# Two phases and the last sums of a sparse second layer joined into one phase, with two adds per batch on GpSimd

### Which function is being tuned?

```python
x = x + xattn0(layernorm(x), ctx)        # 16 heads
x = x + ffn0(layernorm(x))               # 64 experts, 8 chosen
# second layer, per batch:
attn = softmax(q.T @ k * scale, axis=1)  # 256 x 256 over features
x = x + attn_out                         # einsum('bde,bse->bsd', attn, v)
scores = softmax(layernorm(x) @ router.T + expert_bias)
top_w, top_idx = top_k(scores, 4); top_w /= sum(top_w)
out = down(silu(x_n @ gate) * (x_n @ up))   # per chosen expert
x = x + sum(out[top_idx] * top_w)
```

### What was edited?

The features phase, the tiles phase and the last sums become one phase. Features go one batch per step, with steps overlapping by one batch; the two widest adds of a batch's 8 rows stay on the vector engine and the two narrow ones (256 wide, the second brings in x) go to GpSimd. The second layer routes like the first: each token's extended row, with expert weights and targets in it, is scattered straight into its experts' lists in DRAM. Unused rows of a tile are cleared by an indirect write, tiles are loaded from the lists by ScalarE's queue, and outputs carry their weight. Constants of the phase load at the end of the phase before. The core of the diff:

```diff
     def dve_choose(self, dve, link, b):
-        nc = self.nc
+        nc, E = self.nc, self.layer.experts
+        logits = self.logits[:, 0:E]
         dve.wait_ge(self.scored, b + 1)
-        nc.vector.tensor_copy(self.logits[:], self.ps_logits).then_inc(self.logits_read, 1)
+        if b >= 1:
+            dve.wait_ge(self.expo_ready, b)
+        if self.gate_bias is None:
+            nc.vector.tensor_copy(logits, self.ps_logits).then_inc(self.logits_read, 1)
+        else:
+            nc.vector.tensor_tensor(logits, self.ps_logits, self.gate_bias[:], ALU.add).then_inc(self.logits_read, 1)
         dve.wait_ge(self.logits_read, b + 1)
-        link(nc.vector.max(self.best[:], self.logits[:]))
+        link(nc.vector.max(self.best[:], logits))
         nc.vector.tensor_scalar(self.minus_top[:], self.best[:, 0:1], -1.0, None, ALU.mult).then_inc(self.top_known, 1)
-        link(nc.vector.match_replace(self.taken[:], self.best[:], self.logits[:], LOWEST))
-        nc.vector.tensor_scalar(self.held.mask[:, b, :], self.taken[:], LOWEST, None, ALU.is_le).then_inc(self.mask_ready, 1)
+        if self.spare:
+            link(nc.vector.tensor_copy(self.picks[:, 0:self.layer.chosen], self.best[:, 0:self.layer.chosen]))
+        link(nc.vector.match_replace(self.taken[:], self.picks[:], self.logits[:], LOWEST))
+        nc.vector.tensor_scalar(self.held.mask[:, b, :], self.taken[:, 0:E], LOWEST, None, ALU.is_le).then_inc(self.mask_ready, 1)
...
+        if self.spare:
+            link(self.nc.vector.scalar_tensor_tensor(self.junk[:], self.expo[:], 1.0, self.held.mask[:, b, :], ALU.mult, ALU.mult,
+                                                     accum_out=self.total[:]))
         self.nc.vector.reciprocal(self.share[:], self.total[:]).then_inc(self.share_ready, 1)
...
+    def dve_roots(self, link, step, which):
+        nc, n = self.nc, step % 2
+        half, full, work = self.half[:, which], self.full[:, which], self.work[:, which]
+        root, shift = self.root[:, n, which], self.shift[:, n, which]
+        mean, variance = self.mean_var[:, which, 0], self.mean_var[:, which, 1]
+        link.free(nc.vector.tensor_scalar(half, variance, EPS, -0.5, ALU.add, ALU.mult))
+        link(nc.vector.tensor_scalar(full, variance, EPS, None, ALU.add))
+        link(nc.vector.tensor_scalar(root.bitcast(I32), full.bitcast(I32), -0.5, float(0x5F3759DF), ALU.mult, ALU.add))
+        for _ in range(NEWTON):
+            link(nc.vector.tensor_tensor(work, root, root, ALU.mult))
+            link(nc.vector.tensor_tensor(work, work, half, ALU.mult))
+            link(nc.vector.scalar_tensor_tensor(root, work, 1.5, root, ALU.add, ALU.mult))
+        nc.vector.scalar_tensor_tensor(shift, mean, -1.0, root, ALU.mult, ALU.mult).then_inc(self.ready, 1)
...
+def second_phase(nc, consts, x_all, inputs, rows_dram, listed_dram, rows_out, experts, out_dram):
...
         @block.sync
         def _(sp):
+            for b in range(B):
+                sp.dma_start(rows[b][:], by_batch[b]).then_inc(rows_loaded[b], 16)
             last = groups(sp)
+            for u in range(U):
+                experts.load(sp, 0, u)
             with sp.Fori(1, last + 1) as i:
                 for u in range(U):
                     sp.wait_ge(down_done, i * U + u - U + 1)
+                    sp.sem_inc(sp_parted, 1)
                     experts.load(sp, i, u)
+            for u in range(U):
+                sp.wait_ge(stored[u], last * 16 + 16)
+                sp.sem_inc(sp_parted, 1)
+            for b in range(B):
+                sp.dma_start(rows[b][:, 0:layer.chosen, :], out_by_batch[b]).then_inc(last_loaded[b], 16)
...
         @block.gpsimd
         def _(pool):
+            nc.gpsimd.memset(empty[:], SKIP_FLOAT).then_inc(empty_set, 1)
+            link = Link(pool, link_g)
+            for b in range(-2, B):
+                if b + 2 < B:
+                    pool.wait_ge(quartered, b + 3)
+                    two = rows[b + 2]
+                    link(nc.gpsimd.tensor_tensor(two[:, 0, :], two[:, 0, :], two[:, 1, :], ALU.add))
+                    nc.gpsimd.tensor_tensor(two[:, 0, :], two[:, 0, :], x_all[:, b + 2, :], ALU.add).then_inc(added, 1)
+                if b >= 0:
+                    for k in range(layer.chosen):
+                        routing.pool_scatter(pool, b, k)
             last = groups(pool)
...
+            def pick_index(i, u):
+                c = pool.value_load(experts.tile_column[0:1, bass.ds(i * U + u, 1)], min_val=0, max_val=layer.columns + 2 * U - 1)
+                nc.gpsimd.tensor_copy(index[u][:], experts.clear_rows[:, bass.ds(c, 1)]).then_inc(index_ready, 1)
+            def clear(i, u):
+                pool.wait_ge(index_ready, i * U + u + 1)
+                pool.sem_inc(parted, 1)
+                to = bass.IndirectOffsetOnAxis(ap=index[u][:], axis=0)
+                nc.gpsimd.indirect_dma_start(listed_dram, to, empty[:], None, bounds_check=E * TOKENS + 2 * U * P - 1,
+                                             oob_is_err=False).then_inc(cleared[u], 16)
             def scatter(i, u):
                 to = bass.IndirectOffsetOnAxis(ap=target[u][:], axis=0)
...
+                    pool.wait_ge(cleared[u], i * 16 + 16)
+                    pool.sem_inc(parted, 1)
+                    pick_index(i + 1, u)
+                    pool.wait_ge(out_kept, i * U + u - U + 1)
+                    pool.sem_inc(parted, 1)
+                    scatter(i - 1, u)
+                    clear(i + 1, u)
+            for u in range(U):
+                pool.wait_ge(out_kept, last * U + u + 1)
+                pool.sem_inc(parted, 1)
+                scatter(last, u)
...
         @block.tensor
         def _(pe):
+            def score(b):
+                if b == 0:
+                    inputs.wait(pe)
+                pe.wait_ge(normed, b + 1)
+                if b >= 1:
+                    pe.wait_ge(expo_ready, b)
+                for c in range(2):
+                    op = nc.tensor.matmul(ps_scores[:, c, :], inputs.keys[:, b, c * P:(c + 1) * P], x_norm[b % 2][:], start=True, stop=True)
+                op.then_inc(scored, 1)
+            def bring_x(b):
+                pe.wait_ge(added, b + 1)
+                if b >= 2:
+                    pe.wait_ge(x_kept, b - 1)
+                nc.tensor.matmul(ps_x[b % 2], consts.identity[:], rows[b][:, 0, :], start=True, stop=True)
+            def attend(b):
+                pe.wait_ge(vals_ready, b + 1)
+                for c in range(2):
+                    op = nc.tensor.matmul(ps_x[b % 2], vals_shared[b % 2][:, c, :], expo[b % 2][:, c, :], start=False, stop=c == 1,
+                                          skip_group_check=True)
+                op.then_inc(attended, 1)
+            for t in STEPS:
+                if 0 <= t < B:
+                    score(t)
+                    bring_x(t)
+                if 1 <= t <= B:
+                    routing.pe_turn(pe, t - 1)
+                    routing.pe_score(pe, t - 1)
+                if 0 <= t < B:
+                    attend(t)
+                if 1 <= t <= B:
+                    routing.pe_rank(pe, t - 1)
+            plan.pe_count(pe)
+            plan.pe_rows(pe)
...
         @block.scalar
         def _(act):
+            for t in STEPS:
+                if t >= 2:
+                    routing.act_weights(act, t - 2)
+                if 0 <= t < B:
+                    act.wait_ge(top_known, t + 1)
+                    if t >= 2:
+                        act.wait_ge(attended, t - 1)
+                    for c in range(2):
+                        op = nc.scalar.activation(expo[t % 2][:, c, :], ps_scores[:, c, :], ACT.Exp,
+                                                  bias=minus_top[t % 2][:, c:c + 1], scale=scale, accum_out=total[t % 2][:, c:c + 1])
+                    op.then_inc(expo_ready, 1)
+                if 1 <= t <= B:
+                    norms.act_apply(act, t, 1, experts.extended[:, t - 1, 0:D], ps_x[(t - 1) % 2], routing.normed)
+                if t + 1 < B:
+                    if t >= 1:
+                        act.wait_ge(scored, t)
+                    norms.act_apply(act, t, 0, x_norm[(t + 1) % 2][:], rows[t + 1][:, 0, :], normed)
+                if 1 <= t <= B:
+                    routing.act_keep_turned(act, t - 1)
+                if 0 <= t < B:
+                    act.wait_ge(share_ready, t + 1)
+                    for c in range(2):
+                        op = nc.scalar.activation(vals_shared[t % 2][:, c, :], inputs.vals[:, t, c, :], ACT.Copy, scale=share[t % 2][:, c:c + 1])
+                    op.then_inc(vals_ready, 1)
+                if 1 <= t <= B:
+                    b = t - 1
+                    nc.scalar.activation(x_all[:, b, :], ps_x[b % 2], ACT.Copy).then_inc(x_kept, 1)
+                    routing.act_exponentials(act, b)
...
+            def load_tile(i, u):
```

(130 more changed lines are left out.)

776 lines of the change are left out of this document (233 added, 543 removed).

### What does the profiler show before the change?

One profiled execution on the slowest core, in us unless ns is written; L12 is line 12 of the kernel. 1 busy time (PEld: TensorE's weight loads), 2 busy tenths in 40 slices (PEclk: granted clock), 3 DMA queues, 4 the chain that ended last, 5 costly groups with the idle time before them and its releaser, 6 DMA issues. The chain is left out here.

```text
span 789.5 us, 11100 instructions
## 1 busy us (share of the span) xinstructions
PE 482.6 (61%) x3303; PEld 363.0 (46%) x3303; DVE 378.5 (48%) x1226; ACT 208.3 (26%) x533; POOL 340.2 (43%) x464
## 2 busy tenths in 40 slices
PE   2715967877785307987889811353420698989920
PEld 1611533433442207976778701233310688878820
DVE  8945555877763522433434415768650122222317
ACT  0540453545564103322223201120200222222200
POOL 9474110554454542544446420011352466666610
PEclk9965895988896557999999955565655799999975
DMA  5299996653764967999965209400016399999716
GB/s 161 60 197 290 333 292 169 178 146 114 236 212 151 345 276 229 294 314 294 316 200 168 74 30 369 177 1 21 7 29 199 90 286 287 292 289 299 247 38 254
DMA packets 83087, 157.19 MB, mean 199 GB/s; under 512 B 12523, under 2 KB 53493, under 8 KB 81248
## 3 DMA queue, kind: packets, MB, share of 16 engines
q1 hardware_dynamic: 57808, 99.75, 40.2%
q0 software_dynamic: 13168, 32.02, 11.9%
q10 hardware_dynamic: 12064, 24.84, 10.5%
HBM read 102.95 MB, written 56.12 MB: 201 GB/s over the span
## 5 line engine op out<-in xcount | busy, mean ns | idle before, releaser
L1148 DVE TENSOR_REDUCE at_top<-at_ps_top 128x2 f32<-128x512 f32 x128 | 83.2, 684 | 62.0 <-PE at_ps_top L1059 53.6
L1517 POOL DMA_INDIRECT rows<-hd_out,hd_rows x64 | 62.2, 972 | 74.4 <-DVE hd_out L1468 44.0
L1220 ACT ACTIVATE at_prob<-at_ps_score 128x512 f32<-128x512 f32 x128 | 72.3, 593 | 54.0 <-PE at_ps_score L1077 42.2
L1370 PE MATMUL hd_ps_up<-hd_x_turned,e_arena 128*128 128x160 f32 x512 | 85.5, 312 | 0.0
L1370 PEld LDWEIGHTS hd_ps_up<-hd_x_turned,e_arena 128*128 128x128 f32 x512 | 78.9, 198 | 8.9 <-issue 6.2
L1675 PE MATMUL l_ps_up<-l_x_turned,e_up_w 128*112 128x128 f32 x672 | 82.2, 276 | 0.0
L1675 PEld LDWEIGHTS l_ps_up<-l_x_turned,e_up_w 128*112 128x112 f32 x672 | 81.0, 180 | 2.6
L845 POOL DMA_INDIRECT held<-e_extended,e_address x64 | 62.8, 981 | 34.5 <-issue 18.9
L642 POOL DMA_INDIRECT table<-choice,ft_r_address x32 | 30.6, 958 | 105.4 <-DVE ft_r_address L633 96.6
L1059 PE MATMUL at_ps_top<-e_arena 96*128 96x256 bf16 x256 | 58.1, 317 | 25.9 <-PEq L110 22.6
L1077 PE MATMUL at_ps_score<-e_arena 99*128 99x256 bf16 x256 | 54.5, 305 | 12.6 <-DMA e_arena<-at_top_rows 8.9
(11 more groups left out here) (277 smaller groups left out, 845.0 us busy)
## 6 DMA issues: line engine op xcount, KB each, us to landing
e_arena<-in_weights SPq DMA_DIRECT2D x52, 384.0 KB
e_up_w<-in_up SPq DMA_DIRECT2D x42, 448.0 KB
held<-e_empty ACTq DMA_DIRECT2D x16, 960.0 KB
hd_rows<-held SPq DMA_DIRECT2D x15, 768.0 KB
e_down_w<-in_down SPq DMA_DIRECT2D x42, 224.0 KB
ft_g_rows<-rows SPq DMA_DIRECT2D x8, 1024.0 KB
parts<-op_parts SPq DMA_DIRECT2D x8, 576.0 KB
e_arena<-in_weights ACTq DMA_DIRECT2D x12, 384.0 KB
```

Of the source, the lines that this page charges most:

```text
L1148: nc.vector.reduce_max(top[:, 2 * h:2 * h + 2], ps_top[at % TOPS][:], AX_X).then_inc(top_found, 1)
L1220: nc.scalar.activation(prob[at % RING][:], ps_score[at % SCORES][:], ACT.Exp, scale=scale).then_inc(prob_ready, 1)
L1370: op = nc.tensor.matmul(ps_up[e % 2][:, part, :], w[:, k, part * P:(part + 1) * P], x_turned[g % 2][:, j, k, :], start=k == 0, stop=k == 1)
L1517: nc.gpsimd.indirect_dma_start(rows_out, to, out_ap, None, bounds_check=TOKENS * LAYER0.chosen - 1, oob_is_err=False).then_inc(semaphore, 16)
```

### What were the times without the change?

| stretch of the span, us | what it holds | PE busy | DVE busy | POOL busy | TensorE clock | DMA share |
|---|---|---|---|---|---|---|
| 490 to 540 | features, two groups | 22.97 | 35.97 | 7.66 | 0.57 | 0.27 |
| 540 to 570 | features, last group | 12.27 | 23.58 | 5.42 | 0.61 | 0.01 |
| 580 to 608 | plan, table, barrier | 1.69 | 7.48 | 11.47 | 0.50 | 0.51 |
| 608 to 768 | tiles | 125.67 | 37.85 | 90.51 | 0.93 | 0.73 |
| 768 to 789.5 | last sums | 0.00 | 13.83 | 0.00 | 0.50 | 0.66 |

### Did it help?

The edit cost 2.7% of the run time.

The changed kernel takes 810.12 us (median of 10 runs, 803.91 to 814.12) where the kernel before, run beside it, takes 788.31 us (784.37 to 792.24). The ratio is 1.0267, its 95% interval 1.0229 to 1.0306: slower, and outside the predicted range. The profiled execution has a span of 807.7 us against 789.5 us.

A forecast was written before the change was run, and what follows sets the result against it. The prediction took the change to act on a chain of hand-offs after the first layer's experts. Features +24, start of tiles -14, tile loop +2 and end -10 summed to +2, so 791 us, range 777 to 806.

The forecast's parts named there:

- The tile loop stays as it is, plus 2: Loop over the second layer's tiles: unchanged except 2 us more for wider rows and clears.
- Plus 24: Features stage, first wide add to plan: per-batch steps, five with scatters ahead of adds, make it 134 us instead of 110.
- the places: Features step: the vector engine's work on the addresses the scatters need, put at 2 us before them.
- Minus 14: Plan to first tile load: no table reload, but six picks and a clear first, 10 us instead of 24.5.
- Minus 10: End: loads follow the last scatter without a barrier and a batch's sum hides behind the next load, saving 10 us.
- 2 us more per step in hand-offs, 810 us: Features steps: each loses 2 us more in hand-offs, giving 810 us; slower by over 1% had chance 0.38.
- The sum of +2: Whole kernel: features, start of tiles, tile loop and end together add 2 us, so 791 us, no change.

### Why was the prediction wrong?

**The outcome and its causes.** The kernel became 21.8 us slower (788.31 to 810.12 us in the medians, 789.5 to 807.7 in the spans of the profiled executions), because two losses outweigh the gains. By the profiles the loop over the second layer's tiles grew from 139.8 to 159.9 us, and the stage of features from 110.3 to 127.2 us; the start of the tiles gained 7.7 us and the end 10.3 us. What makes the loop long is one instruction a tile, the indirect write on GpSimd that clears unused rows. With the clears done ahead of the loop, and only the picks of their indices left in it, the loop takes 127.1 us; with an indirect write put back that skips every row, 159.8 us. What makes the features long is an order: in GpSimd's program the adds of one batch stand behind the four scatters of an earlier one. With only that order turned round the kernel takes 794.82 us, 1.0073 of before (1.0032 to 1.0114).

**"The tile loop stays as it is, plus 2": the step that failed.** The forecast gave wider rows and clears together 2 us, without a working, so the instruction that clears was priced at next to nothing. It is not cheap, and its price is not in the rows: the loop is 159.9 us with real clears, 164.4 with the same writes to an array nobody reads, 159.8 with all rows skipped, and 127.1 and 129.3 without the instruction. So it costs (159.8 - 127.1) / 42 = 0.78 us a tile. GpSimd is busy with it for 0.97 us, yet GpSimd itself is not full (12.32 of 20 us). That price is hidden in the difference to before, because GpSimd's gather of the rows, also one indirect instruction a tile, left the loop in the same change: the loop of before with a gather and a scatter took 139.8. Scatter alone 127.1, scatter and clear 159.8; the net 20 us is what a clear costs more than a gather, as far as these loops compare. A gather in the changed loop was not tried, so why a clear costs more than a gather stays open.

Three other readings of the loop were tried and fell. A shorter chain inside the tile (silu to product 0.42 us instead of 1.51) gave a loop of 162.8 us; row loads moved to SyncE's queue 165.0; both weights in one transfer, 128 packets a tile instead of 240, 156.6. The second agrees with the Trainium skill, "DMA: Bandwidth & Descriptors", section "Issuing engines are not separate DMA queues", which says that transfers share the same 16 engines whoever starts them. The Trainium skill, "DMA: Bandwidth & Descriptors", section "Anatomy of one DMA — SWDGE (gpsimd) path", lists descriptor generation as a small and variable part of a transfer's fixed time of about 2 us. In this trace GpSimd is busy for 0.97 us with each of these instructions, whether it writes rows or not; how much of that is the making of descriptors, and what share it has in the 32.7 us that 42 of them add to the loop (159.8 - 127.1), no run here shows.

**"Plus 24" for the features: right in kind, too large.** The prediction had five steps of about 16 us, where scatters hold up the adds, and 134 us in all, so 54 for the rest of the stage. The five steps take 76.4 us (506.33 to 582.76), 15.3 each, and the rest 50.8, and the stage grew by 16.9 us, not 24. Four scatters and two adds take 6.3 us where 6.6 were reckoned (5.2 for the scatters, though four times 0.98 + 0.3 is 5.1, and 1.4 for the adds). From the end of the roots to the next first scatter it is 5.8 us (546.35 to 552.12) where 4.7, and 2 for the places, were estimated. The cause is as named: in a step four scatters (0.96 to 0.98 us and 0.30 us between them) run ahead of the adds, and the vector engine idles 3.92 us. With the adds ahead of the scatters the stage takes 107.8 us, with the adds on the vector engine 106.9: the move to GpSimd is worth nothing, its order 19 us.

**"Minus 14" between plan and tiles: half of it.** The first load of rows was to stand 10 us behind the plan. The plan ends at 604.96 us, the first clear starts at 610.89 and the loads at 616.63, since six picks and the clears go ahead: 11.7 us, nearly as forecast. The missing term is the landing. From the first load to the first turn it takes 8.0 us (616.63 to 624.59), where from the first gather to the first turn it took 2.8 (613.29 to 616.13). SyncE issues the weights of the first six tiles from 607.50 to 617.86, and from 616.6 to 624.6 us the DMA share is 1.04; in the kernel before they were issued from 589.66 to 601.71, and from 608 to 616 us the share was 0.10. No run moved the weights, so this cause is read from the traces and not tested. So the first turn comes 19.6 us behind the plan, where it was 27.3.

**"Minus 10" at the end: right**, 10.3 us.

**"2 us more per step in hand-offs, 810 us": the right time by the wrong way.** This was the strongest way to slower that the prediction named. 810.12 us came, but the steps were shorter than forecast, and the 20 us are in the loop; that the number fits is luck. The sum of +2 held two errors of opposite sign, 7 us too much for features and 18 us too little for the loop, beside 6 us too much gain in between.

**What stays open** is how the write holds up the others. In four of the five gaps the silu starts 4.4 to 5.1 us after the recorded (modelled) end of its products; in the fifth TensorE itself is slow, at the lower clock. Over all 42 tiles the median of that delay is 1.44 us in the changed kernel, 1.04 with the skipped writes and 0.31 in the kernel before; with the pick alone it is 0.04 in every tile. At such times some of SyncE's register instructions (moves, arithmetic and branches) take about 0.7 us: 20 took over 0.6 us from 600 us on in the changed kernel, 4 in the kernel before, and none from 690 to 860 us of the run with the pick alone. The trace doesn't tell what they wait for. Both repairs in one kernel were not run; 794.82 less the 159.8 - 127.1 that the write costs the loop would be an estimated 762 us, if the clears could be had without an indirect write in the loop and for nothing elsewhere. Done ahead of the loop they put 74 us between the plan and the first turn (93.8 us instead of 19.6).

### What carries over to other kernels?

An engine's program is a queue: before moving work to an engine with spare time, look at what stands ahead of it there, and put what the next step needs ahead of what nobody waits for. Do not price an indirect DMA by its bytes alone: here one without a row cost as much as one with rows. In a loop that other transfers feed, price it by the length of the loop with and without it. To test a suspect in a loop, put it back without its effect (rows skipped, results unread): that separates the instruction from its data and its waits.

### What did the runs show of the hardware that was not expected?

An indirect write of GpSimd whose 128 rows are all skipped is busy 0.97 us, as long as one that writes, and leaves 48 packets; 42 of them lengthen a loop from 127.1 to 159.8 us. With one such instruction a tile fewer, DMA's share rises from 0.80 to 1.05 (252 to 262 GB/s, then 333 to 338) and TensorE's busy time from 16.24 to 20.00 of 20 us. While the other engines stall, some register instructions on SyncE take 0.7 us, which from 690 to 860 us of the run with the pick alone none did.

After a gap the granted clock of TensorE falls. In the window of 780 to 800 us of the loop with skipped writes it is 0.91 on average, and 1.00 in the same window without them. In the changed kernel TensorE stood idle for 3.83, 3.14, 3.92 and 3.53 us, until 662.07, 696.44, 736.91 and 769.71 us; within 1 us of the end of each pause the clock went to 0.50, the lower of its two levels, 1.2 GHz, from 662.8, 697.0 and 737.9 us for 3.4 us each and from 768.7 us for 6.8 us.
